# First loads over three queues, x and context of two tiles ahead, the first down product after k and v, and the spare filling one tile a step

### What does this kernel compute?

```python
def attn(x, context):                      # x: 64 x 64 x 256
    q = rms_norm(x @ w_q.T + b_q, g_q)
    k = rms_norm(context @ w_k_img.T + b_k_img, g_k_img)
    v = context @ w_v_img.T + b_v_img
    return attention(q, k, v) @ w_o.T + b_o
x = x + attn(layernorm(x), ctx_2048)
xf = layernorm(x)                          # 4096 tokens
tw, ti = top_k(softmax(xf @ gate_w.T), 4)
for e in range(32):
    g = silu(xf @ Rg.T @ Ug[e].T @ Cg[e].T)
    u = xf @ Ru.T @ Uu[e].T @ Cu[e].T
    y += w[:, e] * (g * u @ Rd.T @ Ud[e].T @ Cd[e].T)
x = x + y + shared(xf)
```

### What was edited?

Before step 0 SyncE issues x(0), ident, wq, x(1), context(0), wkv and context(1). ScalarE's queue issues seven small constants at the program's start, and GpSimd's issues the eight later ones after the first reciprocal root of step 0. SyncE's number table is loaded at the stage's end. In step 1 TensorE does the down product of expert 0 behind k and v and ScalarE copies it last; in all other steps its place is as before. ScalarE runs one small activation at its start. The spare filling is written one tile of 128 rows (16 pieces of 8 rows) in each of steps 2 to 33 in place of four large transfers. The array `spare` is read as 32 tiles.

```diff
-        loads_first = [(ident, "ident"), (wq, "wq"), (bq, "bq")]
-        loads_next = [(wkv, "wkv"), (bk, "bk"), (gq, "gq"), (gk, "gk"), (headmask, "headmask"), (ones, "ones"),
-                      (bv, "bv")]
+        loads_first = [(ident, "ident"), (wq, "wq")]
+        loads_next = [(wkv, "wkv")]
+        loads_small = [(bq, "bq"), (bk, "bk"), (gq, "gq"), (gk, "gk"), (headmask, "headmask"), (ones, "ones"),
+                       (bv, "bv")]
...
+                def first_loads():
+                    load_x(0, 0)
+                    constants(sp, loads_first, ld_first)
+                    load_x(1, 1)
+                    load_ctx(0, 0)
+                    constants(sp, loads_next, ld_next)
+                    load_ctx(1, 1)
...
                 def body(s, ph):
                     i, b = s, ph % 2
-                    if live(i, TILES):
-                        if past(i, 2):
-                            sp.wait_ge(xn1_done, i - 1)
-                        sp.dma_start(xin[:, b, :], at(x_t, i)).then_inc(ld_x[b], 16)
-                    if at_step(s, 0):
-                        constants(loads_first, ld_first)
...
+                    if live(i, TILES) and past(i, 2):
+                        sp.wait_ge(xn1_done, i - 1)
+                        load_x(i, b)
+                        sp.wait_ge(kv_psum, i - 1)
+                        load_ctx(i, b)
...
-                    if at_step(s, 0):
-                        constants(loads_then, ld_then)
...
-                    if isinstance(s, int) and TILES <= s < TILES + 4:
-                        n = SPARE * P // 4
-                        k = s - TILES
-                        sp.dma_start(xs_d[DUMP + k * n:DUMP + (k + 1) * n, :], a["spare"][k * n:(k + 1) * n])\
+                    i = s - 2
+                    if live(i, SPARE):
+                        sp.dma_start(at(spare_rows, i), at(a["spare"].rearrange("(t a b) d -> t a (b d)", t=SPARE, a=16), i))\
                             .then_inc(st_fill, 16)
+                first_loads()
+                run(sp, body)
                 sp.dma_start(tile_no[:, :], a["tileno"]).then_inc(ld_no, 16)
...
# TensorE
                     x_turn(s, ph)
-                    down_product(s, ph)
+                    if not at_step(s, 1):
+                        down_product(s, ph)
...
                     scores(s, ph)
+                    if at_step(s, 1):
+                        down_product(s, ph)
...
# ScalarE
+                constants(act, loads_small, ld_next)
                 act.wait_ge(preset, 3)
+                nc.scalar.activation(zsum[:, 0, :], mhalf[:, :], ACT.Copy)
...
+                    if at_step(s, 1):
+                        act.wait_ge(down_psum, 1)
+                        nc.scalar.activation(col(down_w, e), down_ps, ACT.Copy).then_inc(down_kept, 1)
...
# GpSimd, behind the reciprocal root of the first norm
+                    if at_step(s, 0):
+                        constants(pool, loads_then, ld_then)
...
# VectorE
                     if at_step(s, 1):
-                        dve.wait_ge(ld_first, 16 * len(loads_first))
+                        dve.wait_ge(ld_next, 16 * (len(loads_next) + len(loads_small)))
```

More of the change, by code:

```diff
@@ L294, in build @@
             ctx_t = a["ctxt"].rearrange("p c (t k) -> t p c k", k=P)
+            spare_rows = xs_d[DUMP:DUMP + SPARE * P, :].rearrange("(t a b) d -> t a (b d)", t=SPARE, a=16)
             def run(eng, body):
@@ L318, in at_step, with constants, load_x, load_ctx @@
                 return isinstance(s, int) and s == n
+            def constants(eng, loads, done):
+                for tile, name in loads:
+                    src = a[name].broadcast_to([P, DIM]) if name in ("bq", "bk", "bo") else a[name]
+                    eng.dma_start(tile[:], src).then_inc(done, 16)
             @block.sync
             def _(sp):
[L322 to L325, removed]
+                def load_x(i, b):
+                    sp.dma_start(xin[:, b, :], at(x_t, i)).then_inc(ld_x[b], 16)
+                def load_ctx(i, b):
+                    src = ctx_t[i] if isinstance(i, int) else \
+                        ctx_t[bass.ds(i, 1), :, :, :].rearrange("t p c k -> (t p) c k")
+                    sp.dma_start(ctxt[:, b, :, :], src).then_inc(ld_ctx[b], 16)
+                def first_loads():
[5 more added lines that the diff above has]
+                    load_ctx(1, 1)
@@ L341, in body @@
-                    if at_step(s, 0):
-                        constants(loads_next, ld_next)
+                    if live(i, TILES) and past(i, 2):
[3 more added lines that the diff above has]
+                        load_ctx(i, b)
                     i, b = s - 2, ph % 2
@@ L379, in body @@
                         sp.dma_start(srd_w[0:SLAST, 2, :], a["srd"][2 * P:SHARED]).then_inc(ld_shared, 16)
-                    if isinstance(s, int) and TILES <= s < TILES + 4:
-                        n = SPARE * P // 4
-                        k = s - TILES
-                        sp.dma_start(xs_d[DUMP + k * n:DUMP + (k + 1) * n, :], a["spare"][k * n:(k + 1) * n])\
+                    i = s - 2
+                    if live(i, SPARE):
+                        sp.dma_start(at(spare_rows, i), at(a["spare"].rearrange("(t a b) d -> t a (b d)", t=SPARE, a=16), i))\
                             .then_inc(st_fill, 16)
+                first_loads()
+                run(sp, body)
                 sp.dma_start(tile_no[:, :], a["tileno"]).then_inc(ld_no, 16)
-                run(sp, body)
-                sp.wait_ge(st_fill, 16 * 4)
+                sp.wait_ge(st_fill, 16 * SPARE)
                 sp.wait_ge(ld_shared, 4 * 16)
@@ L465, in kv_in @@
                     if at_step(s, 1):
-                        pe.wait_ge(ld_next, 16 * len(loads_next))
+                        pe.wait_ge(ld_next, 16 * (len(loads_next) + len(loads_small)))
                     if past(i, 1):
@@ L653, in body @@
                     e = s - 1
-                    if live(e, EXPERTS):
+                    if live(e, EXPERTS) and not at_step(s, 1):
                         act.wait_ge(down_psum, e + 1)
@@ L887, in k_bias @@
                     if at_step(s, 1):
-                        dve.wait_ge(ld_next, 16 * len(loads_next))
+                        dve.wait_ge(ld_next, 16 * (len(loads_next) + len(loads_small)))
                     dve.wait_ge(kv_psum, i + 1)
```

### What did one profiled run look like?

The page is one execution under the profiler, slowest core; times in us unless marked ns, Lnnn a source line. Parts: engine busy times, 40 slices in busy tenths (PEclk is TensorE's granted clock), DMA queues, the critical chain, the costliest instruction groups (busy, mean ns, idle before and its releaser), DMA issues.

```text
span 835.1 us, 22131 instructions
## 1 busy us (share of the span) xinstructions
PE 765.4 (92%) x6030; PEld 637.6 (76%) x6031; DVE 583.5 (70%) x2018; ACT 470.4 (56%) x1410; POOL 490.7 (59%) x700
## 2 busy tenths in 40 slices
PE   4899999999999999745999999999999999999996
PEld 2566666666666666525989998999899989889996
DVE  2578888888888888753656665666566656388787
ACT  2678888888888888723444444444344444233332
POOL 1125666666666666666555555555555555587776
PEclk9999999999999999967999999999999999999998
DMA  7345756555555555658544444344444445598881
GB/s 200 103 127 168 220 178 180 180 178 176 180 178 176 176 176 163 198 196 286 158 131 122 126 132 129 123 127 131 126 125 127 131 121 164 180 334 276 285 273 45
DMA packets 101890, 142.02 MB, mean 170 GB/s; under 512 B 16171, under 2 KB 83043, under 8 KB 101219
## 3 DMA queue, kind: packets, MB, share of 16 engines
q1 hardware_dynamic: 83235, 96.99, 39.2%
q0 software_dynamic: 14592, 40.99, 13.9%
q10 hardware_dynamic: 4032, 3.67, 1.3%
HBM read 86.73 MB, written 58.82 MB: 174 GB/s over the span
## 4 chain that ended last, share of the span: by engine, by line
PE 85%; DMA 4%; issue 3%; DVE 3%; SPq 1%; ACT 1%; POOL 1%; POOLq 0%; DVEq 0%; ACTq 0%
PE bank L1245 9%; PE bank L1253 9%; PE bank L472 6%; PE bank L1267 6%; PE bank L1269 6%; PE bank L1278 4%; PE bank L1260 4%; PE bank L529 4%; PE bank L419 4%; PE bank L436 4%; PE bank L505 4%; PE bank L547 3%; PE bank L458 3%; PE bank L1316 3%; PE bank L1296 2%
## 5 line engine op out<-in xcount | busy, mean ns | idle before, releaser
L1378 POOL DMA_INDIRECT yt_d<-yo,name_i x160 | 157.8, 986 | 29.4 <-issue 19.9
L771 POOL DMA_INDIRECT xs_d<-rgu,sloti x128 | 128.5, 1004 | 39.5 <-issue 32.5
L1422 DVE TENSOR_TENSOR h<-bank,gated 128x176 f32<-128x176 f32 x160 | 54.7, 342 | 86.5 <-ACT gated L1331 86.0
L1245 PE MATMUL bank<-down_w,rdt 128*128 x320 | 97.6, 387 | 18.5 <-issue 17.4
L1253 PEld LDWEIGHTS bank<-ht,rd_w 88*128 88x128 f32 x640 | 96.6, 191 | 8.4 <-issue 0.4
L1327 ACT ACTIVATE rdt<-bank 128x128 f32<-128x128 f32 x160 | 44.4, 278 | 103.2 <-PE bank L1253 103.1
L1331 ACT ACTIVATE gated<-bank 128x176 f32<-128x176 f32 x160 | 50.8, 318 | 86.6 <-PE bank L1269 86.6
L1253 PE MATMUL bank<-ht,rd_w 88*128 88x128 f32 x640 | 97.6, 274 | 0.0
L1376 POOL TENSOR_TENSOR fence<-ones 128x1 f32<-128x1 f32 x160 | 29.6, 185 | 112.0 <-DVE name_i L1412 111.6
L1411 DVE COPY yo<-bank 128x256 f32<-128x256 f32 x160 | 67.3, 421 | 24.8 <-PE bank L1245 24.6
L1417 DVE COPY ht<-bank 88x256 f32<-88x256 f32 x160 | 67.3, 420 | 21.5 <-PE bank L1260 12.3
(11 more groups left out here) (163 smaller groups left out, 1906.8 us busy)
## 6 DMA issues: line engine op xcount, KB each, us to landing
xg<-xs_d SPq DMA_DIRECT2D x160, 128.5 KB, 2.1
got<-yt_d SPq DMA_DIRECT2D x32, 512.0 KB, 5.3
raw<-in_raw SPq DMA_DIRECT2D x32, 496.0 KB
v<-v SPq DMA_DIRECT2D x128, 34.0 KB, 2.0
xs_d<-in_spare SPq DMA_DIRECT2D x4, 1028.0 KB, 6.3
xin<-in_x SPq DMA_DIRECT2D x32, 128.0 KB
ctxt<-in_ctxt SPq DMA_DIRECT2D x32, 128.0 KB
xres<-in_x SPq DMA_DIRECT2D x32, 128.0 KB
```

The costliest lines, as they stand in the source:

```text
L771: nc.gpsimd.indirect_dma_start(xs_d, bass.IndirectOffsetOnAxis(sloti[:, b, k:k + 1], 0), rgu[:, b, k, :], None)\
L1245: nc.tensor.matmul(y_ps[b], rdt[:, b, :], weight(down_w, DOWN), start=True, stop=True)\
L1378: nc.gpsimd.indirect_dma_start(yt_d, bass.IndirectOffsetOnAxis(name_i[:, b, :], 0), yo[:, b, :], None)\
```

### How fast was the old version?

| What | Before |
|---|---|
| median of 3 runs | 837.47 us (835.49 to 838.66) |
| the profiled execution, time and span | 836.83 us, 835.1 us |
| granted TensorE clock, mean | 0.979 |
| TensorE busy | 765.4 us, 92% |
| VectorE busy | 583.5 us, 70% |
| GpSimd busy | 490.7 us, 59% |
| chain that ended last | PE 85%, DMA 4%, DVE 3%, issue 3% |

### What was predicted before the run?

The start was taken as bound by transfers and TensorE's program order, the steady steps by a full TensorE. Sum: 837.5 - 4.9 (start) + 0.4 (filling) - 1.0 (stage's end) = 832.2 us, range 828.5 to 836.5.

### Faster or slower?

The kernel now needs 0.51% less time.

| What | Before | After |
|---|---|---|
| median, 22 runs each | 837.58 us | 833.07 us |
| ratio, 95% interval | | 0.9949 (0.9934 to 0.9964) |
| the profiled execution, time and span | 836.83, 835.1 us | 835.35, 833.6 us |
| TensorE busy | 765.4 us | 766.3 us |

The medians lie 4.51 us apart; the interval of the ratio holds 3.0 to 5.5 us. No work was saved: TensorE is busy as long as before. Single executions of one kernel spread over some 7 us (830.55 to 837.83 for the changed one), and the profiled one of the changed kernel was among its longer ones, so the two traces differ by only 1.5 us in span. They show where time moved; how much it is worth is for the medians.

What follows compares the result with a forecast made beforehand.

Steps and rivals of the forecast that it cites:

- the main cause: Start of the kernel: TensorE waits 4.67 us for expert 0's raw weights, and q, k and v come only behind their product.
- 4.9 us for the start: First stage's start: step 2 opens at about 13.5 us instead of 18.43, 4.9 us saved that carries through.
- 0.4 us charged for the filling: First stage's steady steps: one more transfer a step, DMA busy 0.43 and TensorE full, costs 0.4 us in all.
- 1.0 us for the end of the stage: First stage's end: some 0.7 us direct gain at GpSimd's scatters and 0.3 for shorter waits elsewhere, 1.0 us saved.
- q was to start near 6.8 us: Start: with x(1) early, table load ahead of first data and q, k, v before the raw product, q starts near 6.8 us.
- The keys were to be ready near 10.5 us: Start: keys ready near 10.5 us, if wkv has landed by 8 us as before.
- From key bias to the turn of x(1): Start: the old 1.74 us from key bias to the next turn would put step 2 at 12.4 us.
- What was to hold step 2 back to 13.5 us: Start: expert 0's up products and expert 1's raw weights, delayed by bytes ahead, hold step 2 to about 13.5 us.
- The early table load: Start: the table load of 1.28 us is moved ahead of the first data, helping q start near 6.8 us.
- The strongest counter-case: First stage: filling delays the next x and context, 0.25 us in each of 32 steps, 8 us, giving 839.6; no separate chance.
- The chain's piece of 5.22 us of scatter landing: First stage's end: scatters wait behind megabyte transfers up to 371.7, but GpSimd issues until 372.5, so direct gain some 0.7 us.

### Why was the prediction right, and which terms it mis-sized?

The change made the kernel faster by 4.5 us (ratio 0.9949, interval 0.9934 to 0.9964). The prediction had 5.3 us, 832.2 us against a measured 833.07. It had the direction and the main cause. That the sum came so near is in part luck: it was made of 4.9 us for the start, 0.4 us charged for the filling and 1.0 us for the end of the stage, and the traces show 3.3 us at the start and nothing sure in the other two places.

**Main cause, as foreseen.** The gain is made in the first 15 us, by TensorE no longer waiting for 496 KB of raw weights ahead of q, k and v (4.67 us in the kernel before). With the down product put back ahead and all else of the change kept, TensorE waited 3.64 us for the weights, step 2 opened at 19.17 instead of 15.17 us, and the time was that of the kernel before (ratio 1.0005, 0.9984 to 1.0027). With the start alone, the spare filling as before, the kernel was faster by 2.66 us (0.9970, 0.9949 to 0.9990); with the filling alone it was not faster (1.0000, 0.9982 to 1.0018). Whether the start alone gives all of the 4.5 us, these intervals do not say.

**What the order needs beside it.** The prediction named x(1) and the table load beside the order. With the order they were not enough. The order alone made the kernel slower, 1.0031. A likely reason stands in its trace: VectorE kept the q bias behind the statistics of x(1), which landed at 15.2 us, so TensorE idled 2.81 us, and the granted clock was 0.50 (1.2 GHz) from 19 to 21 us. Order and x(1) gave 0.9995, and with the table load early too 1.0000: k and v waited for the last small constant until 11.23 and 10.75 us, against 9.9 in the changed kernel, and in the second of these kernels the raw weights of expert 1, issued at 13.2 instead of 4.7 us, kept the second down product waiting for 1.65 us, around which the granted clock fell to 0.50 for some 6 us. So the gain came only with the whole list of first loads in the order of their use: x(1), constants and both experts' raw weights ahead of what is used later. Which of these loads counts for how much was not tried one by one.

**The start was mis-sized: 4.9 us predicted, 3.3 measured at the opening of step 2.** (Against the kernel with the old start and only the new filling, whose trace has no early stretch at a low clock, it was 3.6 there and 3.9 at the first tile's residual.) Four steps of that sum failed.

- q was to start near 6.8 us and started at 8.09. wq took 5.1 us to land instead of 2.9, with more transfers in flight beside it, so the first turn came at 6.93 instead of 6.04. The rest was in the sum from the start: from the turn to q it takes 1.16 us even without a table load, of which ScalarE's copy of the turned tile is 0.38, and 6.04 plus that is 7.2, not 6.8.
- The keys were to be ready near 10.5 us; the key bias came at 13.16. The four q matmuls took 2.07 us, against 1.13 a step later, and the four of k and v 3.10, against 1.88. In the kernel with order, x(1) and table load, the same four of k and v took 3.11 us where the granted clock stood at 0.50, so this is the length at 1.2 GHz, though the clock column reads 1.00 in those first microseconds: the work that was pulled forward ran at the slow rate. The last small constant, at 9.9 us, cost little here, as q's own matmuls ran until 10.16; with all loads on one queue, where q was done by 8.4, k and v waited 1.53 us for it.
- From key bias to the turn of x(1) it was to take 1.74 us and took 2.01. ScalarE's copy of the down product, 0.37 us and now the last in the step, stands just ahead of its copy of the up weights, which by the trace the turn waits for.
- What was to hold step 2 back to 13.5 us, the up products of expert 0 and the raw weights of expert 1, did not: TensorE was done with the up products at 14.1 us and then stood idle until ScalarE's copies were through, and the second down product waited for nothing.

The early table load was counted at its 1.28 us. Without it q started 1.18 us later and step 2 opened 1.71 us later, and the kernel was 1.96 us under the kernel before, with an interval (0.9961 to 1.0006) that also holds no difference. The Trainium skill, page "ScalarE: Activation LUTs", section "What ACT_TABLE_LOAD costs", gives 1283 ns for the load itself, which the traces agree with (1.28 us), and 1380 ns of draining for a switch of sets beside it; the 1.18 and 1.71 us measured are nearer to the load than to that sum.

**The filling in the steady steps: 0.4 us predicted, nothing measured.** From tile 6 to 29 the 23 steps take 236.64 us before and 236.38 with one filling transfer in each. The strongest counter-case, 0.25 us lost in each of 32 steps, did not come about.

**The end: 1.0 us predicted, nothing shown.** The chain's piece of 5.22 us of scatter landing looked large and was nearly all hidden behind GpSimd, which issued scatters until 372.5 us in any case. From last residual to last scatter it took 16.72 us before and 16.29 after; but 16.32 with the large transfers still there in the kernel with the new start only. So even the 0.4 us may not be theirs. On to TensorE's first turn of the expert stage it took 23.31 us before and 23.76 after, 23.20 with the new start only and 22.05 with the filling only: single traces, in no order that the filling explains.

**A place that the prediction did not look at.** In the step from tile 4 to tile 5 the shared expert's weights (1.1 MB) are loaded beside raw weights, and the next x, issued behind them, comes late. The step's length follows VectorE's wait for that x. It was 10.92 us with 0.84 us of wait before, and 12.76 with 2.77 in the changed kernel; in all seven traces in which that wait is under 3 us, length less wait is 9.96 to 10.08 us. In the two longest, 14.91 us with the down product put back ahead and 15.45 without the early table load, the waits were 3.55 and 3.95 us, and the granted clock then was 0.50 for some 3 us. What makes x late is open. The four kernels with neither the filling nor the whole new list of loads waited 0.84 to 1.51 us, the five with the filling 1.94 to 3.95, but the new start without the filling 3.20 us. So the filling may cost a microsecond or more here, and so may the earlier start; each is one trace.

### What carries over to other kernels?

At a pipeline's start the order of the first products counts as much as the order of the loads: work that needs the largest transfer goes last, if nothing in that step needs its result. But one engine's new order pays only when the other engines' programs, and the loads for the step after, are in order too; each of three partial versions of this change was worth nothing or less. A long DMA piece in the chain of waits is worth only what is left when the engine that queued behind it has issued what it had to issue anyway. And a sum built from lengths at full clock is too short for work that is pulled forward into the first microseconds: k and v took 3.10 us there, 1.88 a step later.

### What did the runs show of the hardware that was not expected?

- TensorE's four k and v matmuls took 3.10 us in the changed kernel's first step (2.35 to 3.78 us in the other kernels) and 1.88 us in the second, while the granted clock of both stretches reads 1.00. In the kernel before, the first down product took 1.22 us and the second 0.60. Only the lengths give the rate away. The Trainium skill, page "TensorE: Matmul & The Clock Gate", section "Part 1: The HAM clock gate", warns that the recorded clock events can't always be trusted, which fits this.
- GpSimd issued the eight later constants in 0.53 to 0.78 us each, SyncE its first loads in 0.39 to 0.69 us. Sharing them between three queues brought no time that shows (0.9963 with one queue, 0.9949 with three, intervals overlapping), and wq took 5.1 us to land with three queues and 3.0 with one.
- In several traces TensorE stood idle, began again, and was then granted 0.50 for some 3 us: 2.81 us idle with the new order alone (0.50 from 19 to 21 us), 3.45 us without the early table load (0.50 from 90 to 93 us). Ahead of step 3 both the kernel before and the one without the early table load stood idle for 2.22 us; the first then had 0.50 from 29 to 32 us, the second 1.00 from 26 to 32 us.
- SyncE's issue of one transfer, mostly 0.3 to 0.7 us, took 2.18 us in the step that loads the shared expert's weights (raw weights at 72.57 us in the changed kernel) and 1.85 us in the kernel before (shared weights at 77.89 us).
